# A second chunk's products ahead of the first router's end, an earlier norm, and roots spread over more slots, in an attention and expert kernel

### What is the reference?

```python
x = x + xattn(layernorm(x), ctx_1024, ...)       # q and k are layer-normed per head
t = layernorm(x)
probs = softmax(t @ gate_weight.T)               # 32 experts
topv, topi = top_k(probs, 8)                     # normalised, kept if >= 0.05, normalised again
# for each expert e, with combine weight c_e (zero if not chosen):
g, u = split(t @ w_gu[e].T)                      # 256 -> 96 and 96
out += (silu(g) * u) @ w_d[e].T * c_e            # 96 -> 256
x = x + out
```

### What does the change do?

Ahead of the loop, the transposes of the second norm (`x2_transposes`) run before the last query tile instead of behind it and 12 fewer dummy products stand around them. The gate and up products of the second chunk (`up(0, 1, ...)`) move from the loop's start to before the combined weights' transposes; ScalarE copies the first chunk's up bank to `hid[0]`, so that the bank is free before the routing weights exist, and VectorE gates the first chunk in the middle of the router. Inside the loop the roots of the head norms and of the second norm are done as a seed with one round and then one round in each of two further slots; both halves of the second norm, its transposes and the router's first steps move by one slot in groups 1 and 2, and the shift that group 0's table had is dropped.

```diff
-    return {k + (k >= 48): v for k, v in steps.items() if k >= 9}
+    return {k: v for k, v in steps.items() if k >= 9}
...
+            def copy_up():
+                act.wait_ge(sem["up"], 1)
+                A.activation(hid[0][:], U_BANK, ACT.Copy).then_inc(sem["u_sb"], 1)
...
             query_squares(1, 0)
-            query_squares(1, 1)
             x2_high(0, 0)
             x2_high(0, 1)
+            query_squares(1, 1)
...
             gate_tanh(0)
+            copy_up()
+            gate_tanh(1)
             copy_combined(0)
...
-40: [(copy_pT, 3)], 42: [(ctx_high, 1)], 53: [(x2_high, 0), (x2_high, 1)], 56: [(copy_logits,)], 60: [(logit_exp,)],
+40: [(copy_pT, 3)], 42: [(ctx_high, 1)], 54: [(x2_high, 0), (x2_high, 1)], 57: [(copy_logits,)], 60: [(logit_exp,)],
...
+                        if s == 1 and i > 1:
+                            gate_tanh(i)
                         if s == 1 and i:
-                            gate_tanh(i)
                             hidden_high(i - 1)
...
-            def head_scale(g):
-                newton_rest(heads_rs)
+            def head_round(g):
+                newton_round(heads_rs, nw[:, 0, 0:2 * TILES * HEADS], nw[:, 1, 0:2 * TILES * HEADS])
...
             def scale2(g):
-                norm_scale(1)
+                newton_seed(mv[:, 1, :, 1], 1.0, LN_EPS, rl[:, 1, :])
+            def scale2_round(g):
+                newton_round(rl[:, 1, :], nw[:, 0, 0:TILES], nw[:, 1, 0:TILES])
...
-                V.tensor_tensor(hid[i % 2][:], U_BANK, cb[i % CB_RING][:], ALU.mult).then_inc(sem["uc"], 1)
+                if i == 0:
+                    dve.wait_ge(sem["u_sb"], 1)
+                V.tensor_tensor(hid[i % 2][:], U_BANK if i else hid[0][:], cb[i % CB_RING][:], ALU.mult).then_inc(sem["uc"], 1)
...
             router_scale(0)
+            early_stored()
+            gated(0)
             router_fallback(0)
             router_active(0)
             router_weights(0)
-            early_stored()
-            gated(0)
+            gated(1)
             polish(7, heads_rs, 0, 128)
             key_norm(1, 0)
             key_norm(1, 1)
             shared_up(0)
+            shared_up(1)
...
-            heads = {..., 3: [(head_seed,)], 4: [(head_scale,)], 5: [(key_norm, 0)],
+            heads = {..., 3: [(head_seed,)], 4: [(head_round,)], 5: [(head_round,), (key_norm, 0)],
...
-                47: [(moments2, 1)], 48: [(scale2,)], 50: [(norm2, 0)], 51: [(norm2, 1)], 54: [(x2_low, 0), (x2_low, 1)],
-                59: [(router_max,)], 61: [(router_top,)], 62: [(router_scale,)], 63: [(router_fallback,)],
+                47: [(moments2, 1)], 48: [(scale2,)], 49: [(scale2_round,)], 50: [(scale2_round,)], 51: [(norm2, 0), (norm2, 1)],
+                55: [(x2_low, 0), (x2_low, 1)], 60: [(router_max,)], 61: [(router_top,)], 62: [(router_scale,)], 63: [(router_fallback,)],
...
-                wait(("gt", "uc")[part], i)
+                if part and i == 1:
+                    pe.wait_ge(sem["u_sb"], 1)
+                else:
+                    wait(("gt", "uc")[part], i)
...
             project_q(1, 0)
-            project_q(1, 1)
-            busy(6, bank=FF[:, 1, :])
+            project_q_tile(1, 1, 0)
             x2_transposes(0, 0)
+            x2_transposes(0, 1)
+            project_q_tile(1, 1, 1)
             busy(3, bank=FF[:, 1, :])
-            x2_transposes(0, 1)
-            busy(4, bank=FF[:, 1, :])
             logits_turned(0)
             busy(3, bank=FF[:, 1, :])
             logits(0)
             up(0, 0, 0)
             up(0, 0, 1)
-            busy(20, bank=FF[:, 3, :])
+            busy(9, bank=FF[:, 3, :])
+            up(0, 1, 0)
+            up(0, 1, 1)
+            busy(2, bank=FF[:, 3, :])
             combined_transposes(0)
+            busy(3, bank=FF[:, 2, :])
...
-                40: [(project_o, 0)], 41: [(attend, 3)], 45: [(project_o, 1)], 51: [(x2_transposes, 0)],
-                52: [(x2_transposes, 1)], 55: [(logits_turned,)], 58: [(logits,)], 68: [(combined_transposes,)]}
+                40: [(project_o, 0)], 41: [(attend, 3)], 45: [(project_o, 1)], 52: [(x2_transposes, 0)],
+                53: [(x2_transposes, 1)], 56: [(logits_turned,)], 59: [(logits,)], 68: [(combined_transposes,)]}
...
-                        if s < 2 and i:
+                        if s < 2 and i > 1:
                             up(u, j, s)
```

More of the change, by code:

```diff
@@ L177, in build @@
         "k_mean k_centred wq_hi wk_hi wv_hi wo_hi wq_lo wk_lo wv_lo wo_lo wk_bias wq_bias wo_bias ones zero_v par_k split_hi split_lo ring_hi up_lo dn_lo dve pool hold down_m acc_b y_end h_end lo_end "
-        "par_in q_mean var ln seed shift pT_b first ones_in sel_in spread spread_sb both_in gate_w lT lT_sb")
+        "par_in q_mean var ln seed shift pT_b first ones_in sel_in spread spread_sb both_in gate_w lT lT_sb u_sb")
     sem = {n: nc.alloc_semaphore(f"s_{n}") for n in names.split()}
@@ L1171, in _ @@
             shared_up(0)
+            shared_up(1)
             query_norm(1, 0)
             query_norm(1, 1)
-            heads = {1: [(key_sums, 0)], 2: [(key_sums, 1)], 3: [(head_seed,)], 4: [(head_scale,)], 5: [(key_norm, 0)],
+            heads = {1: [(key_sums, 0)], 2: [(key_sums, 1)], 3: [(head_seed,)], 4: [(head_round,)], 5: [(head_round,), (key_norm, 0)],
                      6: [(key_norm, 1)]}
@@ L1196, in _ @@
                         k = 3 * j + s
-                        if s == 1 and i:
+                        if s == 1 and i > 1:
                             gated(i)
-                        if s == 2 and i:
+                        if s == 2 and i > 1:
                             shared_up(i)
@@ L1291, in half_transposes, with project @@
                 ins.then_inc(sem[name], 1)
-            def project(dst_bank, parts, w_col, bias, early=False):
-                for p in range(2):
+            def project(dst_bank, parts, w_col, bias, early=False, tiles=(0, 1)):
+                for p in tiles:
                     dst = AT[:, dst_bank, p * D:(p + 1) * D]
@@ L1316, in x_transposes, with project_q_tile @@
                     half_transposes(xn, h, X0 + h, "xT")
+            def project_q_tile(g, h, p):
+                pe.wait_ge(sem["wq_bias"], 1)
+                pe.wait_ge(sem["x_lo"], 2 * g + h + 1)
+                pe.wait_ge(sem["res"], 2)
+                ins = project(X0 + h, x_parts(g, h), W_Q, B_Q, tiles=(p,))
+                if p:
+                    ins.then_inc(sem["q"], 1)
             def project_q(g, h):
@@ L1323, in project_q @@
                 pe.wait_ge(sem["x_lo"], 2 * g + h + 1)
-                if g == 1 and h:
-                    pe.wait_ge(sem["res"], 2)
                 project(X0 + h, x_parts(g, h), W_Q, B_Q, g == 0).then_inc(sem["q"], 1)
```

### Where does the old version spend its time?

How to read it: one execution, slowest core, us unless ns; L and a number is a source line. 1 busy time by engine, 2 the same in 40 slices (tenths; PEclk the granted TensorE clock), 3 DMA queues, 4 the chain that set the end, 5 groups by cost and what they waited for, 6 DMA issues and landing times.

```text
span 576.3 us, 10199 instructions
## 1 busy us (share of the span) xinstructions
PE 547.9 (95%) x3698; PEld 452.6 (79%) x3698; DVE 367.7 (64%) x738; ACT 227.9 (40%) x408; POOL 313.9 (54%) x246
## 2 busy tenths in 40 slices
PE   7989999999999979999999999999999999999996
PEld 7878878777877867878887887878887788888884
DVE  5897665898585857789355657489355743333333
ACT  3575436455545423443443333443323232323231
POOL 3087006589677554458445454548444466565652
PEclk9999979999999989999999999999999999999999
DMA  8376828587758669799656548798656749879981
GB/s 295 126 242 260 304 81 252 127 282 240 268 206 295 211 212 266 228 240 253 189 186 202 186 149 265 216 246 253 183 177 200 230 148 328 268 238 277 263 225 38
DMA packets 84386, 127.58 MB, mean 221 GB/s; under 512 B 7504, under 2 KB 42480, under 8 KB 84336
## 3 DMA queue, kind: packets, MB, share of 16 engines
q1 hardware_dynamic: 81744, 123.77, 71.0%
q10 hardware_dynamic: 2592, 3.15, 1.6%
HBM read 103.56 MB, written 23.33 MB: 220 GB/s over the span
## 4 chain that ended last, share of the span: by engine, by line
PE 76%; DVE 16%; issue 3%; POOL 3%; ACT 2%; DVEq 0%; POOLq 0%; ACTq 0%
PE FF L1233 20%; PE FF L1235 19%; PE FF L1234 19%; PE FF L1518 2%; PE AT L1380 2%; PE AT L1398 2%; PE AT L1235 2%; PE AT L1234 2%; PE AT L1233 2%; DVE prob L930 1%; PE AT L1289 1%; PE AT L1355 1%; DVE hid L1067 1%; DVE kn L801 1%; POOL prob L424 1%
## 5 line engine op out<-in xcount | busy, mean ns | idle before, releaser
L435 POOL TENSOR_TENSOR h_lo<-hid,h_hi 128x512 fp32r<-128x512 f32 x95 | 124.4, 1310 | 139.2 <-ACT h_hi L638 139.2
L431 POOL TENSOR_TENSOR hid<-t_gate,hid 128x512 f32<-128x512 f32 x95 | 123.3, 1298 | 81.6 <-DVE hid L1067 81.6
L1233 PE MATMUL FF<-x_hi,up_w 128*128 128x512 f32 x384 | 156.2, 407 | 10.8 <-DVE t_gate L1051 6.5
L1051 DVE SCALAR_TENSOR_TENSOR t_gate<-t_gate,FF 128x512 f32<-128x512 f32 x96 | 65.7, 685 | 147.2 <-ACT t_gate L626 147.0
L1235 PE MATMUL FF<-x_hi,up_w 128*128 128x512 f32 x384 | 151.2, 394 | 0.0
L1234 PE MATMUL FF<-x_lo,up_w 128*128 128x512 f32 x384 | 151.0, 393 | 0.0
L626 ACT ACTIVATE t_gate<-FF 128x512 f32<-128x512 f32 x96 | 57.5, 599 | 226.6 <-PE FF L1235 226.3
L1233 PEld LDWEIGHTS FF<-x_hi,up_w 128*128 128x128 f32 x384 | 72.9, 190 | 30.5 <-issue 8.4
L1235 PEld LDWEIGHTS FF<-x_hi,up_w 128*128 128x128 f32 x384 | 72.8, 190 | 15.9
L1234 PEld LDWEIGHTS FF<-x_lo,up_w 128*128 128x128 f32 x384 | 73.0, 190 | 13.3
L1067 DVE TENSOR_TENSOR hid<-FF,cb 128x512 f32<-128x512 f32 x96 | 66.2, 689 | 19.0 <-PE FF L1235 15.8
(11 more groups left out here) (207 smaller groups left out, 737.0 us busy)
## 6 DMA issues: line engine op xcount, KB each, us to landing
up_w<-w_dram SPq DMA_DIRECT2D x79, 512.0 KB, 5.0
dn_w<-w_dram SPq DMA_DIRECT2D x79, 256.0 KB, 4.9
cb<-c_dram SPq DMA_DIRECT2D x63, 192.0 KB, 4.0
w_dram<-up_w SPq DMA_DIRECT2D x17, 512.0 KB, 4.0
wr<-w_ffn SPq DMA_DIRECT2D x21, 384.0 KB, 5.1
cb<-c_dram SPq DMA_DIRECT2D x62, 128.0 KB, 3.7
w_dram<-ws SPq DMA_DIRECT2D x7, 768.0 KB, 8.7
w_dram<-dn_w SPq DMA_DIRECT2D x17, 256.0 KB, 4.2
```

The lines of the kernel that those rows point to most:

```text
L431: G.tensor_tensor(hid[i % 2][:], t_gate[i % 2][:], hid[i % 2][:], ALU.mult).then_inc(sem["h"], 1)
L435: G.tensor_tensor(h_lo[i % 3][:], hid[i % 2][:], h_hi[i % 3][:].bitcast(F32), ALU.subtract)\
L1051: V.scalar_tensor_tensor(t_gate[i % 2][:], t_gate[i % 2][:], 1.0, G_BANK, ALU.add, ALU.mult)\
L1233: T.matmul(dst, left[0], right[0], start=first, stop=False)
```

### How fast was the old version?

| What | Value |
|---|---|
| Time, median of 3 | 574.82 us (573.82 to 575.05) |
| Profiled execution | 578.2 us, its span 576.3 us |
| TensorE busy | 547.9 us (95%) |
| VectorE busy | 367.7 us (64%) |
| ScalarE busy | 227.9 us (40%) |
| GpSimd busy | 313.9 us (54%) |
| Chain that ended last | TensorE 76%, VectorE 16% |
| Granted TensorE clock, 70 to 84 us | 0.86 |
| Granted TensorE clock, 84 to 87 us | 0.53 |
| Granted TensorE clock, 87 to 541 us | 0.99 to 1.00 |

### What was expected?

TensorE, busy 95% of the span, was taken to set the end, so only its idle or dummy time could be won. 4.5 us ahead of the loop plus 2.5 in it made 7 us: 567.8 us, range 564.0 to 572.5.

### Faster or slower?

Faster: a run takes 1.0% less time than it did.

The changed kernel takes 570.39 us (568.50 to 570.93, five executions) where before takes 574.82 us (573.82 to 575.20): 4.4 us less, a ratio of 0.990 with a 95% interval of 0.9873 to 0.9926. The forecast was 567.8 us with a range of 564.0 to 572.5.

What follows compares the result with a forecast made beforehand.

Steps and rivals of the forecast that it cites:

- The second norm's low half would end 2.4 us earlier: Ahead of the loop: with its transposes first, the second norm's low half ends near 64.3 us instead of 66.7.
- The gating inside the router would cost 0.9 us: In the router: a gating of 0.7 us and a short tanh wait leave the combined weights about 1.5 us earlier.
- The second chunk's products would take 4.8 us off the stretch behind the router: Ahead of the loop: products holding TensorE from 82.68 to 87.45 us replace 4.6 us of dummies, saving 4.8 us.
- The 1.9 us given back for the clock: Ahead of the loop: if the low clock falls on the third chunk instead, 1.9 us of the 6.3 is lost.
- The whole part ahead of the loop, 4.5 us: Ahead of the loop: 1.5 us from earlier combined weights plus 4.8 from the second chunk's products, less 1.9, counted as 4.5.
- The loop, 2.5 us out of waits of roughly 6: In the loop: shorter root pieces remove waits of roughly 6 us over three groups; some moves elsewhere, so 2.5 counted.
- Slower through low clock and new waits, 576.5 us: Low clock through the third chunk, plus new router waits in each group, give 576.5 us; chance of slower 0.05.

### Why was the prediction right in direction and too high in size?

The change made the kernel 4.4 us faster; 7 us was forecast. The main cause of the gain is two things of nearly equal weight. The second norm's transposes, put ahead of the last query products and freed of 20 passes of dummy products around them, made the norm, the router and the first routing weights earlier: done alone, this takes 2.3 us off the time. The shorter root pieces and shifted slots of the loop, done alone, take 2.0 us off. Within each of the two, no run tells the pieces apart; by the rows the dummies left out are up to 2.0 of the 2.4 us that TensorE gained at the transposes. The main cause of the shortfall is a load that the forecast had no term for.

- **The second norm's low half would end 2.4 us earlier.** Right. It ended at 64.31 us instead of 66.67.
- **The gating inside the router would cost 0.9 us, so that the combined weights come 1.5 us earlier.** Right. They started at 75.51 us instead of 77.02, behind a gating of 0.69 us and a wait of 0.30.
- **The second chunk's products would take 4.8 us off the stretch behind the router, or 2.9 if the low clock moved on to the third chunk.** Wrong; this step made the sum too large. With the gating's 0.9 taken off, the forecast's terms leave 2.0 us. Done alone, with the norm left where it was, the move was worth 1.0 us by the medians and 0.6 us among executions at full clock; on top of the earlier norm it added 0.4 and 0.3.
  The step left out a load. Chunk 3's weights (those of the fourth chunk) were asked for only once the routing weights' store had landed, at 80.59 us, and TensorE waited 1.31 us for them at 86.18. With that load issued at 70.16 us, the wait went, chunk 3 started at 84.50, and the kernel took 567.38 us, some 1.5 us less than the changed kernel at like clocks. In before the same order of loads cost TensorE nothing, since it came to chunk 3 later.
  The 1.9 us given back for the clock was about the right size for another reason. The 4.8 us was a length at half clock: in the profiled execution of before, TensorE was granted 0.50 from 80 to 86 us, and that execution took 578.2 us where the median is 574.8. A profile of the loop's changes alone, with the same program up to this point, ran the stretch at full clock and began chunk 3 at 88.36 us instead of 91.56. So about 2.9 us (3.2 less 0.35 that it was already ahead) of what the profile seemed to offer were not in the typical time. The fall did not move to the third chunk: the stretch ran at full clock after.
- **The whole part ahead of the loop, 4.5 us** (6.3 less 1.9 is 4.4). Mis-sized: done alone it measured 2.7 us by the medians and 2.5 at full clock.
- **The loop, 2.5 us out of waits of roughly 6.** About right: 2.0 us by the medians, 2.2 at full clock. Which waits would go was only half right. In groups 1 and 2 a wait of 0.68 us for the gating beside the norm went, and one of 1.0 us at the head norms became 0.5. In group 0 the norm's wait rose from 0.99 to 2.20 us, and the router's fell from 3.02 to 1.48; together with the wait just ahead of them (1.08 before, 1.23 after) group 0 gained 0.2 us of waits, where groups 1 and 2 gained 1.2 us each.
- **Slower through low clock and new waits, 576.5 us.** It did not come. Ahead of the loop the clock stayed at its upper level in the profile after. One fall is left, around 172 us, behind the wait of 2.20 us for the norm.

That the clock differs between executions of one program was the piece that one profile could not show: before took 573.3 to 574.9 us where the mean granted clock was 0.999 or more, and 577.6 to 580.2 where it was 0.991 or less. The Trainium skill's page "TensorE: Matmul & The Clock Gate" (Part 1) states that the engine has two clock levels, set by its recent activity, and that the same kernel meets a different number of slow products at its start from run to run. A spread from run to run is seen here too: 51 executions of before had mean clocks from 0.988 to 1.00, though the falls in the trace lie inside the kernel, near 80 and 206 us.

### What carries over to other kernels?

Before a stretch is priced from a profile, look at its granted clock, and at whether the profiled execution's own time lies at the median: a low clock in it can be an accident of that execution, and what it seems to offer is then not in the time.
When work is moved ahead of a chain, look at what the next steps wait for in every queue: an in-order queue that issues a later load behind a wait for that chain gives the gain back, and issuing the load first may be worth more than the move (here 1.5 us against 0.6 at like clocks).
Clearing the chain itself paid in full: with the dummies and a few products out of the way of a norm's transposes, 2.4 us on the chain became 2.3 us of time.

### What did the runs show of the hardware that was not expected?

Tiny VectorE operations stretched to the end of a GpSimd operation. VectorE's timeline after, in group 0's second norm, and GpSimd's beside it:

```profile
160.65 1.22 DVE L769 TENSOR_SCALAR rl<-nw 128x4 int32<-128x4 int32 x1
161.91 0.17 DVE L773 TENSOR_TENSOR nw<-rl 128x4 f32<-128x4 f32 x1
162.11 1.15 DVE L774 SCALAR_TENSOR_TENSOR nw<-nw 128x4 f32<-128x4 f32 x1
163.29 0.16 DVE L775 SCALAR_TENSOR_TENSOR rl<-nw,rl 128x4 f32<-128x4 f32 x1
...
167.20 3.25 DVE L809 TENSOR_SCALAR kn<-x,mv,rl 128x256 f32<-128x256 f32 x4
```

```profile
160.55 1.30 POOL L416 TENSOR_TENSOR up_w<-wr,up_w 128x512 fp32r<-128x512 f32 x1
161.94 1.29 POOL L435 TENSOR_TENSOR h_lo<-hid,h_hi 128x512 fp32r<-128x512 f32 x1
```

An operation on four elements per partition takes 0.16 to 0.17 us here, or 1.15 to 1.22 when it starts just behind the start of a GpSimd operation of 1.3 us, and then it ends within 0.03 us of that one's end. In group 0 GpSimd also splits the weights. There the changed kernel's two halves of the norm took 3.25 us where group 1 takes 2.44, and TensorE waited 2.20 us for them. That this is why group 0 did not gain at its norm is a reading of the timeline; no kernel was made to test it, and the slots moved by the change are another possible cause. The Trainium skill's page "SBUF — State Buffer" ("Who interferes with whom") states that the port pair that VectorE and GpSimd share is an exclusive lock: where two instructions contend for it, the one that issues first has it for its whole length and the other is blocked. These rows agree with it.
